# Two-layer cross-attention, one core: the last 26 keys of four heads share one transposed tile, probabilities evicted by pair, places worked out anew

## The chip, the cores and the metric

The kernel runs on one core of a Trainium2 chip. The core has TensorE (PE in the rows), VectorE (DVE), ScalarE (ACT), GpSimd (POOL), SyncE (SP), which issues transfers here, and 16 DMA engines. The metric is the device time of one execution in microseconds, as the median of the runs, lower being better. Beside the timed runs there is one execution under the hardware profiler; all rows below are from it.

## The reference, cut to what matters

Tokens are x[2, 2048, 512], and 154 context rows per batch give keys and values. Layer 0 has 8 heads of 64, layer 1 has 16.

```python
# layer 0                                        # H = 512, 8 heads
x = residual + mha(layernorm(x), layernorm(ctx)) # softmax over 154 keys
U = (layernorm(x) @ W_in.T + b_in) @ Bmat        # then a scan over the tokens:
s = silu(s @ A.T) + u_t
x = residual + states @ Cmat + mod
# layer 1                                        # 16 heads, ctx as K and V
q = (x @ Wq + bq); k = (ctx @ Wk + bk); v = (ctx @ Wv + bv)
scores = where(mask == 0, -inf, q k^T / 8)
out = softmax(scores) v                          # per head
x = layernorm(out @ Wo + bo + x) * gamma + beta
```

## The kernel before, in words

Each layer runs a loop over 16 blocks of 256 tokens, written out in full. A block holds two tiles of 128 tokens, and heads go in pairs: 4 pairs per block in layer 0, 8 in layer 1. Operands are split into a high and a low part and each product is three matmuls (`product`, L176 to L178). Between the two loops a stage of its own runs the scan and prepares the keys and values of layer 1; the change does not touch it.

What each engine does is a list of items of a kind, a number and a tile, made by `places`. Each kind has an offset in the tables `UNIT`, `PAIR`, `QUAD`, `TILE`, `DONE`, in units of one tile of one pair; all items are sorted by it, and every engine walks the sorted list and takes its own kinds. So the tables set the order on every engine, and semaphores alone set the time. The kinds that matter here, for a pair n:

- Q (TensorE, L176 to L178): 12 matmuls of 256 columns make the queries of a block; QE (ScalarE) and QL (VectorE) evict them as high and low.
- S (TensorE): 3 matmuls of 308 columns per tile give the scores of both heads; M (VectorE) takes the row minimum, E (ScalarE, L1067) the exponentials with their sums, NR (VectorE) the inverses, NP (GpSimd, L1184 and L1188) the scaled probabilities `normed`. 128 keys of each head fill a 128-wide chunk each; the last 26 keys of both heads, written twice, lie in a third chunk.
- PT (TensorE, L994): three transposes of 128 columns per tile into PSUM bank `PT[nth % 2]`. PH (ScalarE, L1050) evicts 128x384 as the high part, PL (VectorE, L1130) the low part, once per tile.
- PV (TensorE): 8 matmuls of 256 columns, six in `product` and two for the third chunk (L1004, L1005). OH (ScalarE, L1057) and OL (VectorE, L1107) evict the result to `cat`.
- WO (TensorE): for four pairs and each of the two tiles, 4 times 3 matmuls of 512 columns into the one bank `W`. RD (VectorE, L1142) adds it to the residual and so frees the bank for the next tile.
- XT, YT (TensorE, L958): four transposes per tile of the input, and in layer 0 of the normalised output, with XH, XL, YH, YL as evictions. U (layer 0) and SS (layer 1) are small products.
- RN, RP, RQ, RS, RT, ST finish a tile: statistics, scale, shift, store.

Of the eight PSUM banks two hold scores, two are `PT`, one is `W`, and three (`G`) go round among Q, XT, YT, SS, U and PV. A user of such a bank first waits until the user three before it has been drained (`free`, from the table `DRAINED`).

Of the kernel before, what the change touches and what calls it, by code (L numbers as in the profile page):

```python
# [103 lines left out]
TILE = (dict(XT=(-8.5, -7.9), XH=(-8, -7.7), XL=(-7.9, -7.8), LD=(-16.7, -15.5), LN=(-14.2, -11.5), LP=(-11.5, -10.5), LR=(2.7, 4.3), BI=(6.7, 9.6)),
        dict(XT=(-8.7, -8.3), XH=(-8.4, -8.1), XL=(-8, -7.7), LD=(-16.3, -15), SS=(-13.6, -10.6), SD=(-13.8, -10.5), BI=(-3.8, -1.7)))
DONE = (dict(RN=0.1, RP=0.55, RQ=1.25, RS=2.95, YT=2.3, YH=2.8, YL=3, ST=3, U=4.7, UE=5.6),
        dict(RN=0.6, RP=-0.25, RQ=2.25, RS=2.45, RT=4.35, ST=6))
# [1138 lines left out]
```

## Time and profile before

| what | us |
|---|---|
| median of 3 timed runs | 1308.55 (1308.46 to 1311.33) |
| the profiled execution | 1309.96 |
| its span in the trace | 1308.2 |
| TensorE busy in the span | 1237.4 (95%) |
| VectorE, ScalarE, GpSimd busy | 882.0 (67%), 743.4 (57%), 756.8 (58%) |

The span runs from the first to the last instruction of the trace; the profiled execution has 1.8 us more around it. The loop of layer 0 lies at about 73 to 481 us, that of layer 1 at about 573 to 1308. A matmul's row gives a start and a modelled end: matmuls overlap, so what one costs is the distance from its start to the next one's start, not its duration. A row of the timeline with x3 merges three instructions, and its duration runs from the first start to the last end.

### The profile page before, as it was taken

The page shows a single profiled execution, that of the slowest core. Times are in us where ns is not written, and L with a number is a line of the kernel's source. Part 1 is how long each engine was busy: PE and PEld are TensorE (multiplying, and loading weights), DVE is VectorE, ACT ScalarE, POOL GpSimd, SP SyncE. Part 2 cuts the span into 40 slices and gives each one's busy share as a digit, 9 for nine tenths or more (in the row PEclk, how much of TensorE's full clock was granted, in tenths as well). Part 3 has the DMA queues.
Part 4 walks back from the last instruction along what each step waited for, and adds up shares of the span by engine and source line. Part 5 has one row for each costly group of instructions (what it writes and reads, how often), then busy time and mean ns, then how long its engine had stood idle before and what let it go on. Part 6 is the DMA issues. An engine that isn't in the chain of part 4 may idle for free.

```text
span 1308.2 us, 27774 instructions
## 1 busy us (share of the span) xinstructions
PE 1237.4 (95%) x8395; PEld 1101.0 (84%) x8395; DVE 882.0 (67%) x2882; ACT 743.4 (57%) x2560; POOL 756.8 (58%) x1432
## 2 busy tenths in 40 slices
PE   5869999999999958979999999999999999999996
PEld 3559999999999944449999999999999999999995
DVE  6557777777777621667767767777677677677764
ACT  2447666666666624317566656655666565666662
POOL 5047887887887850004466556645664665466556
PEclk9979999999999978989999999999999999999999
DMA  7033222122121122520011001002100110011000
GB/s 232 1 129 114 66 65 70 61 66 81 50 67 64 49 69 77 103 65 2 1 34 34 10 26 34 26 9 57 49 10 25 34 34 10 26 34 34 10 9 33
DMA packets 44160, 64.32 MB, mean 49 GB/s; under 512 B 14213, under 2 KB 16517, under 8 KB 44013
## 3 DMA queue, kind: packets, MB, share of 16 engines
q1 hardware_dynamic: 38348, 60.32, 15.5%
q10 hardware_dynamic: 5665, 2.22, 0.7%
q8 instruction: 70, 1.15, 0.4%
q14 instruction: 77, 0.63, 0.2%
HBM read 44.49 MB, written 18.04 MB: 48 GB/s over the span
## 4 chain that ended last, share of the span: by engine, by line
PE 55%; POOL 0%; DVE 0%; DMA 0%; ACT 0%; POOLq 0%; issue 0%; SPq 0%
PE bank L176 14%; PE bank L178 14%; PE bank L177 14%; PE bank L994 6%; PE bank L965 2%; PE bank L1005 1%; PE bank L1004 1%; PE bank L958 1%; DMA ring_l<-x_dram 0%; DVE ring_l L1142 0%; POOLq L222 0%; ACT L1067 0%; POOL ring_l L1209 0%; POOL ring_l L1213 0%; ACT probs_l L1067 0%
## 5 line engine op out<-in xcount | busy, mean ns | idle before, releaser
L1184 POOL TENSOR_TENSOR normed_l<-probs_l,inv_l 128x256 f32<-128x256 f32 x384 | 236.4, 616 | 353.2 <-DVE inv_l L1126 347.4
L1067 ACT ACTIVATE probs_l<-bank,least_l 128x154 f32<-128x154 f32 x768 | 291.5, 391 | 6.7 <-DVE least_l L1114 3.3
L1050 ACT ACTIVATE probsT_high_l<-bank 128x384 fp32r<-128x384 f32 x384 | 189.2, 493 | 145.2 <-PE bank L994 144.2
L1130 DVE TENSOR_TENSOR probsT_low_l<-bank,probsT_high_l 128x384 fp32r<-128x384 f32 x384 | 211.4, 550 | 45.7 <-ACT probsT_high_l L1050 44.7
L176 PE MATMUL bank<-xT_high_l,wq_high 128*128 128x256 f32 x768 | 232.8, 303 | 3.7 <-DVE xT_low_l L1099 3.7
L178 PE MATMUL bank<-xT_high_l,wq_low 128*128 128x256 f32 x768 | 217.1, 283 | 0.0
L177 PE MATMUL bank<-xT_low_l,wq_high 128*128 128x256 f32 x768 | 217.0, 283 | 0.0
L1119 DVE CUSTOM_DVE_ANT_0 bank<-bank,mask 128x154 f32<-128x154 f32 x512 | 152.2, 339 | 66.7 <-PE bank L178 66.7
L994 PE MATMUL bank<-ident,normed_l 128*128 128x128 f32 x1152 | 188.1, 272 | 0.0
L176 PE MATMUL bank<-wo_high,catT_high_l 128*128 128x512 f32 x384 | 161.2, 420 | 2.5 <-DVE ring_l L1142 2.5
L994 PEld LDWEIGHTS bank<-ident,normed_l 128*128 128x128 f32 x1152 | 144.5, 140 | 20.4
L1067 ACT ACTIVATION_READ_ACCUMULATOR probs_l<-bank,least_l 128x1 f32 x768 | 159.6, 208 | 0.0
L1057 ACT ACTIVATE catT_high_l<-bank 128x256 fp32r<-128x256 f32 x192 | 74.2, 387 | 144.0 <-PE bank L1005 124.4
L176 PEld LDWEIGHTS bank<-xT_high_l,wq_high 128*128 128x128 f32 x768 | 146.6, 191 | 10.2 <-issue 6.5
L178 PE MATMUL bank<-wo_high,catT_low_l 128*128 128x512 f32 x384 | 151.7, 395 | 0.0
L177 PEld LDWEIGHTS bank<-xT_low_l,wq_high 128*128 128x128 f32 x768 | 146.9, 191 | 5.5 <-issue 3.6
L177 PE MATMUL bank<-wo_low,catT_high_l 128*128 128x512 f32 x384 | 151.3, 394 | 0.0
L178 PEld LDWEIGHTS bank<-xT_high_l,wq_low 128*128 128x128 f32 x768 | 146.4, 191 | 0.0
L1188 POOL TENSOR_TENSOR normed_l<-probs_l,inv_l 128x104 f32<-128x104 f32 x384 | 139.3, 363 | 0.0
L1045 ACT ACTIVATE qT_high_l<-bank,nbq 128x256 fp32r<-128x256 f32 x192 | 91.2, 475 | 83.5 <-PE bank L178 83.5
L176 PE MATMUL bank<-kbd,qT_high_l 128*128 128x308 f32 x384 | 136.3, 355 | 1.5 <-ACT probs_l L1067 1.5
L1177 POOL TENSOR_TENSOR ring_l<-ring_l,bo 128x512 f32<-128x512 f32 x64 | 82.6, 1291 | 83.8 <-PE bank L958 83.8
(194 smaller groups left out, 2977.9 us busy)
## 6 DMA issues: line engine op xcount, KB each, us to landing
fresh_l<-in_x_dram SPq DMA_DIRECT2D x32, 256.0 KB, 2.7
ring_l<-in_x_dram SPq DMA_DIRECT2D x32, 256.0 KB, 2.9
x_dram<-out_l SPq DMA_DIRECT2D x32, 256.0 KB, 2.0
ring_l<-x_dram SPq DMA_DIRECT2D x32, 256.0 KB, 2.8
y_dram<-ring_l SPq DMA_DIRECT2D x32, 256.0 KB, 2.0
room<-in_W_qkv_dram SPq DMA_DIRECT2D x3, 1024.0 KB, 14.0
room<-in_Wk_dram SPq DMA_DIRECT2D x1, 2048.0 KB, 7.9
room<-in_Wv_dram SPq DMA_DIRECT2D x1, 2048.0 KB, 7.7
```

The lines of the kernel that those rows point to most:

```text
L176: nc.tensor.matmul(out, sh, mh, start=start, stop=False)
L177: nc.tensor.matmul(out, sh, ml, start=False, stop=False)
L178: return nc.tensor.matmul(out, sl, mh, start=False, stop=stop)
L994: last = nc.tensor.transpose(PT[it.nth % 2][:, P * c:P * c + P], normed[:, side, P * c:P * c + P], ident[:])
L1045: nc.scalar.activation(qt[0][:, n % QUERIES, :], bank_of["Q", n, 0][:, 0:BLOCK], ACT.Identity, bias=l["nbq"][:, u:u + 1]).then_inc(s["q_hi ...
L1050: nc.scalar.activation(pt[0][:, n % 2, :, P * j:P * j + P], by_chunk(PT[it.nth % 2], 3), ACT.Copy).then_inc(s["pt_high"], 1)
L1067: last = nc.scalar.activation(probs[:, it.nth % PROBS, SECOND * h:SECOND * h + KEYS], S[it.nth % 2][:, KEYS * h:KEYS * h + KEYS], ACT.Exp, ...
L1119: last = nc.vector.tensor_tensor_reduce(out=cols, in0=cols, in1=l["mask"][:, batch_of(block_of(n)), :], scale=1.0, scalar=NO_KEY, op0=ALU. ...
L1130: nc.vector.tensor_tensor(low, by_chunk(PT[it.nth % 2], 3), high.bitcast(F32), ALU.subtract).then_inc(s["pt_split"], 1)
L1177: nc.gpsimd.tensor_tensor(x, x, l["bo"][:], ALU.add).then_inc(s["bias_added"], 1)
L1184: nc.gpsimd.tensor_tensor(y[:, 0:2 * P].rearrange("p (h k) -> p h k", h=2), mains, by.unsqueeze(2).to_broadcast([P, 2, MAIN]), ALU.mult)
L1188: nc.gpsimd.tensor_tensor(twice, rest.unsqueeze(1).to_broadcast([P, 2, 2, REM]), by.unsqueeze(1).unsqueeze(3).to_broadcast([P, 2, 2, REM]) ...
```

## The change

Per pair and tile only the two full chunks are transposed (PT: two transposes). The last 26 keys of the two heads are written once by NP, into a tile `rest_normed` that is shared by two neighbouring pairs (a duo: four heads at partitions 0, 32, 64, 96 after the transposition). A new kind PR transposes it, once per tile and duo, into a bank of the group `G`. Four ScalarE copies of 64x256 (RH) evict it as high, each half written to both halves of the partitions, and two VectorE instructions of 64x256 (RL) give the low part. PH and PL now run once per pair, on 128x512. PV of both pairs of a duo waits for RL, and its last matmul uses 64 partitions (`v[0:HD]`). All offsets are new, with a table `DUO` for PR, RH, RL, PV, OH, OL.

```diff
 UNITS = TILES
 GROUP = KC
-PROBS, NORMED, QUERIES, CATS, RINGS = 4, 3, 3, 6, (4, 6)
-DRAINED = dict(Q="Q_drained", XT="x_split", YT="y_split", SS="SS_drained", U="U_drained", PV="O_split")
+PROBS, NORMED, QUERIES, CATS, RINGS, PTS, RESTS = 4, 3, 3, 6, (4, 6), (2, 2), 2
+DRAINED = dict(Q="Q_drained", XT="x_split", YT="y_split", SS="SS_drained", U="U_drained", PV="O_split", PR="rest_split")
...
-UNIT = (dict(S=-3.3, M=-3.1, E=-2.2, NR=-2.2, NP=-2.1, PT=-0.2, PH=0.4, PL=0.5),
-        dict(S=-3.3, M=-2.9, E=-2.5, NR=-1.5, NP=-2.7, PT=0.2, PH=0.1, PL=0.8))
-PAIR = (dict(Q=-6.8, QE=-6, QL=-6, PV=2.4, OH=2.9, OL=3.3),
-        dict(Q=-6.5, QE=-6, QL=-5.8, PV=3, OH=2.9, OL=3.8))
-QUAD = (dict(WO=3, each=0.9, RD=6.3),
-        dict(WO=2, each=0.9, RD=4.9))
...
+UNIT = (dict(S=-3.4, M=-2.9, E=-2.3, NR=-2.2, NP=-2.3, PT=-0.4),
+        dict(S=-3.5, M=-2.9, E=-2.4, NR=-1.6, NP=-3.4, PT=-0.2))
+PAIR = (dict(Q=-6.7, QE=-5.8, QL=-6, PH=1.4, PL=1.2),
+        dict(Q=-6.6, QE=-5.6, QL=-5.7, PH=1.3, PL=2))
+DUO = (dict(PR=2.9, RH=3.6, RL=3.6, PV=(4, 5.3), OH=(4.6, 6.1), OL=(4.4, 5.9)),
+       dict(PR=3.1, RH=3.1, RL=3.9, PV=(4.6, 5.1), OH=(5.1, 5.8), OL=(5.4, 6.2)))
+QUAD = (dict(WO=4.1, each=1.1, RD=7.7),
+        dict(WO=3.5, each=0.9, RD=6.4))
...
+        if k % 2 == 0:
+            for kind, off in DUO[layer].items():
+                for j in range(1 if kind in ("PR", "RH", "RL") else 2):
+                    add(at + (off[j] if isinstance(off, (tuple, list)) else off), kind, k // 2, j)
...
-    pt = [sb(name(f"probsT_{x}"), [P, 2, 3, BLOCK], F32R) for x in ("high", "low")]
+    pts = PTS[layer]
+    pt = [sb(name(f"probsT_{x}"), [P, pts, 2, BLOCK], F32R) for x in ("high", "low")]
+    rest = [sb(name(f"rest_probsT_{x}"), [P, RESTS, 2, BLOCK], F32R) for x in ("high", "low")]
+    nrest = sb(name("rest_normed"), [P, RESTS, TILES, P], F32)
...
             elif it.kind == "PT":
                 side = it.nth % NORMED
                 pe.wait_ge(s["probs_normed"], it.nth + 1)
-                after(pe, s["pt_split"], it.nth - 1)
-                for c in range(3):
-                    last = nc.tensor.transpose(PT[it.nth % 2][:, P * c:P * c + P], normed[:, side, P * c:P * c + P], ident[:])
+                if j == 0:
+                    after(pe, s["pt_split"], n - 1)
+                for e in range(2):
+                    col = BLOCK * e + P * j
+                    last = nc.tensor.transpose(PT[n % 2][:, col:col + P], normed[:, side, P * e:P * e + P], ident[:])
                 last.then_inc(s["pt_filled"], 1)
+            elif it.kind == "PR":
+                bank = free(it)
+                pe.wait_ge(s["probs_normed"], 2 * TILES * (n + 1))
+                for t in range(TILES):
+                    last = nc.tensor.transpose(bank[:, P * t:P * t + P], nrest[:, n % RESTS, t, :], ident[:])
+                last.then_inc(s["rest_filled"], 1)
...
+                k = 2 * n + j
                 bank = free(it)[:, 0:BLOCK]
-                v = l["v"][:, batch_of(block_of(n)), n % per_block, :]
-                high, low = (x[:, n % 2] for x in pt)
-                pe.wait_ge(s["pt_split"], TILES * (n + 1))
+                v = l["v"][:, batch_of(block_of(k)), k % per_block, :]
+                high, low = (x[:, k % pts] for x in pt)
+                pe.wait_ge(s["pt_split"], k + 1)
+                pe.wait_ge(s["rest_split"], n + 1)
                 for e in range(2):
                     vh, vl = (v[:, first + HD * e:first + HD * e + P] for first in (0, V_LOW))
                     product(nc, bank, (vh, vl), (high[:, e, :], low[:, e, :]), start=(e == 0), stop=False)
-                nc.tensor.matmul(bank, v[:, V_REST:V_REST + P], high[:, 2, :], start=False, stop=False)
-                nc.tensor.matmul(bank, v[:, V_REST:V_REST + P], low[:, 2, :], start=False, stop=True).then_inc(s["pv_done"], 1)
+                high, low = (x[:, n % RESTS, j, :] for x in rest)
+                nc.tensor.matmul(bank, v[:, V_REST:V_REST + P], high, start=False, stop=False)
+                nc.tensor.matmul(bank, v[0:HD, V_REST:V_REST + P], low[0:HD, :], start=False, stop=True).then_inc(s["pv_done"], 1)
...
-                act.wait_ge(s["pt_filled"], it.nth + 1)
-                after(act, s["pv_done"], n - 1)
-                nc.scalar.activation(pt[0][:, n % 2, :, P * j:P * j + P], by_chunk(PT[it.nth % 2], 3), ACT.Copy).then_inc(
+                act.wait_ge(s["pt_filled"], TILES * (n + 1))
+                after(act, s["pv_done"], n - pts + 1)
+                nc.scalar.activation(pt[0][:, n % pts].rearrange("p e c -> p (e c)"), PT[n % 2][:], ACT.Copy).then_inc(
                     s["pt_high"], 1)
+            elif it.kind == "RH":
+                act.wait_ge(s["rest_filled"], n + 1)
+                after(act, s["pv_done"], 2 * (n - RESTS + 1))
+                for o in range(2):
+                    for again in range(2):
+                        last = nc.scalar.activation(rest[0][HD * again:HD * again + HD, n % RESTS, o, :],
+                                                    bank_of["PR", n, 0][HD * o:HD * o + HD, 0:BLOCK], ACT.Copy)
+                last.then_inc(s["rest_high"], 1)
...
+                k = 2 * n + j
+                act.wait_ge(s["pv_done"], k + 1)
+                if k >= CATS:
+                    h, c = divmod(k - CATS, GROUP)
...
+                dve.wait_ge(s["rest_high"], n + 1)
+                for o in range(2):
+                    rows = slice(HD * o, HD * o + HD)
+                    last = nc.vector.tensor_tensor(rest[1][0:HD, n % RESTS, o, :], bank_of["PR", n, 0][rows, 0:BLOCK],
+                                                   rest[0][rows, n % RESTS, o, :].bitcast(F32), ALU.subtract)
+                last.then_inc(s["rest_split"], 1)
...
-                high, low = (x[:, n % 2, :, P * j:P * j + P] for x in pt)
-                dve.wait_ge(s["pt_high"], it.nth + 1)
-                nc.vector.tensor_tensor(low, by_chunk(PT[it.nth % 2], 3), high.bitcast(F32), ALU.subtract).then_inc(s["pt_split"], 1)
+                high, low = (x[:, n % pts].rearrange("p e c -> p (e c)") for x in pt)
+                dve.wait_ge(s["pt_high"], n + 1)
+                nc.vector.tensor_tensor(low, PT[n % 2][:], high.bitcast(F32), ALU.subtract).then_inc(s["pt_split"], 1)
...
-                rest = x.rearrange("p (h k) -> p h k", h=2)[:, :, MAIN:KEYS]
-                twice = y[:, 2 * P:3 * P].rearrange("p (c h k) -> p c h k", c=2, h=2)[:, :, :, 0:REM]
-                nc.gpsimd.tensor_tensor(twice, rest.unsqueeze(1).to_broadcast([P, 2, 2, REM]),
-                                        by.unsqueeze(1).unsqueeze(3).to_broadcast([P, 2, 2, REM]), ALU.mult).then_inc(
+                tail = x.rearrange("p (h k) -> p h k", h=2)[:, :, MAIN:KEYS]
+                after(pool, s["rest_filled"], n // 2 - RESTS + 1)
+                y = nrest[:, n // 2 % RESTS, j, HD * (n % 2):HD * (n % 2) + HD].rearrange("p (h k) -> p h k", h=2)[:, :, 0:REM]
+                nc.gpsimd.tensor_tensor(y, tail, by.unsqueeze(2).to_broadcast([P, 2, REM]), ALU.mult).then_inc(
                     s["probs_normed"], 1)
```

Left out are the tables `TILE` and `DONE` (new offsets of the same kinds), the names of semaphores, and OL, which reads `cat` and the bank by pair as OH does. Transposes per duo: 12 before (4 times 3), 10 after (4 times 2, and 2 for PR).

**Layer 0, TensorE, where PV stands behind the transposes.** Before, a PT of the following pair and then PV of a pair; `pt_split_l0` is the semaphore that PL raises per tile:

```order
L994 MATMUL bank<-ident,normed_l 128x128 [waits pt_split_l0,probs_normed_l0]
L994 MATMUL bank<-ident,normed_l 128x128 x2
L176 MATMUL bank<-probsT_high_l,v 128x256 [waits pt_split_l0,O_split_l0]
L177 MATMUL bank<-probsT_low_l,v 128x256
L178 MATMUL bank<-probsT_high_l,v 128x256
L176 MATMUL bank<-probsT_high_l,v 128x256
L177 MATMUL bank<-probsT_low_l,v 128x256
L178 MATMUL bank<-probsT_high_l,v 128x256
L1004 MATMUL bank<-probsT_high_l,v 128x256
L1005 MATMUL bank<-probsT_low_l,v 128x256
```

After, from the last PT of a pair over S and PR to the first matmul of the next Q:

```order
L1007 MATMUL bank<-ident,normed_l 128x128 [waits probs_normed_l0]
L1007 MATMUL bank<-ident,normed_l 128x128
L182 MATMUL bank<-kbd,qT_high_l 128x308 [waits exp_done_l0,Q_drained_l0]
L183 MATMUL bank<-kbd,qT_high_l 128x308
L184 MATMUL bank<-kbd,qT_low_l 128x308
L1013 MATMUL bank<-ident,rest_normed_l 128x128 [waits probs_normed_l0,O_split_l0]
L1013 MATMUL bank<-ident,rest_normed_l 128x128
L182 MATMUL bank<-xT_high_l,wq_high 128x256 [waits x_split_l0,Q_drained_l0]
```

and, behind the other 11 matmuls of that Q, up to the first matmul of PV of the same duo:

```order
L182 MATMUL bank<-wo_high,catT_high_l 128x512 [waits O_split_l0]
L183 MATMUL bank<-wo_low,catT_high_l 128x512
L184 MATMUL bank<-wo_high,catT_low_l 128x512
L1007 MATMUL bank<-ident,normed_l 128x128 [waits pt_split_l0,probs_normed_l0]
L1007 MATMUL bank<-ident,normed_l 128x128
L182 MATMUL bank<-kbd,qT_high_l 128x308 [waits exp_done_l0]
L183 MATMUL bank<-kbd,qT_high_l 128x308
L184 MATMUL bank<-kbd,qT_low_l 128x308
L182 MATMUL bank<-probsT_high_l,v 128x256 [waits rest_split_l0,pt_split_l0,y_split_l0]
```

PV now waits for `rest_split_l0`, which RL raises, and between PR and PV stand one Q, one WO step, one PT and one S. In the block's other duo the same list has one XT (four transposes) more. In layer 1 two WO steps and two S stand there.

**Layer 0, ScalarE, at the same place.** Before, from an eviction of the output's transposes (L1040) to the next queries:

```order
L1040 ACTIVATE yT_high_l<-bank 128x4x128 [waits U_filled_l0,YT_filled_l0]
L1050 ACTIVATE probsT_high_l<-bank 128x3x128 [waits pv_done_l0,pt_filled_l0]
L1067 ACTIVATE probs_l,sums_l<-bank,least_l 128x154 [waits probs_normed_l0,least_ready_l0]
L1067 ACTIVATE probs_l,sums_l<-bank,least_l 128x154
L1045 ACTIVATE qT_high_l<-bank,nbq 128x256 [waits scores_ready_l0,Q_filled_l0]
```

After; L1062 is that eviction, L1072 is PH and L1079 are the four copies of RH:

```order
L1062 ACTIVATE yT_high_l<-bank 128x4x128 [waits U_filled_l0,YT_filled_l0]
L1098 ACTIVATE probs_l,sums_l<-bank,least_l 128x154 [waits probs_normed_l0,least_ready_l0]
L1098 ACTIVATE probs_l,sums_l<-bank,least_l 128x154
L1072 ACTIVATE probsT_high_l<-bank 128x512 [waits pv_done_l0,pt_filled_l0]
L1079 ACTIVATE rest_probsT_high_l<-bank 64x256 [waits pv_done_l0,rest_filled_l0]
L1079 ACTIVATE rest_probsT_high_l<-bank 64x256 x3
```

PH stands directly ahead of RH, and both behind a YH and an E.

**Layer 1, TensorE, the end of the program.** Before, the last PT, two WO steps and the last PV:

```order
L994 MATMUL bank<-ident,normed_l 128x128 [waits pt_split_l1,probs_normed_l1]
L994 MATMUL bank<-ident,normed_l 128x128 x2
L176 MATMUL bank<-wo_high,catT_high_l 128x512 [waits O_split_l1]
L177 MATMUL bank<-wo_low,catT_high_l 128x512
L178 MATMUL bank<-wo_high,catT_low_l 128x512
L176 MATMUL bank<-wo_high,catT_high_l 128x512 [waits O_split_l1]
L177 MATMUL bank<-wo_low,catT_high_l 128x512
L178 MATMUL bank<-wo_high,catT_low_l 128x512
L176 MATMUL bank<-probsT_high_l,v 128x256 [waits pt_split_l1,O_split_l1]
```

After, the last PR, two WO steps and the first of the two last PV:

```order
L1013 MATMUL bank<-ident,rest_normed_l 128x128 [waits probs_normed_l1,rest_split_l1]
L1013 MATMUL bank<-ident,rest_normed_l 128x128
L182 MATMUL bank<-wo_high,catT_high_l 128x512 [waits O_split_l1,W_drained_l1]
L183 MATMUL bank<-wo_low,catT_high_l 128x512
L184 MATMUL bank<-wo_high,catT_low_l 128x512
L182 MATMUL bank<-wo_high,catT_high_l 128x512 [waits O_split_l1]
L183 MATMUL bank<-wo_low,catT_high_l 128x512
L184 MATMUL bank<-wo_high,catT_low_l 128x512
L182 MATMUL bank<-probsT_high_l,v 128x256 [waits rest_split_l1,pt_split_l1,O_split_l1]
```

Before, the two WO steps ahead of the last PV finish a tile, and the next tile's WO (with its wait for `W_drained_l1`) stands behind PV. Now both last PVs come ahead of those steps, and the next tile's WO follows with nothing between; WO in the first rows after PR now waits for `W_drained_l1` too, with one PT and PR ahead of it.

## Rows read from the trace of the kernel before

**Rows 1.** The page: busy time by engine, and TensorE's granted clock in 40 slices.
```profile
PE 1237.4 (95%) x8395; PEld 1101.0 (84%) x8395; DVE 882.0 (67%) x2882; ACT 743.4 (57%) x2560; POOL 756.8 (58%) x1432
...
PEclk9979999999999978989999999999999999999999
```

**Rows 2.** Busy time in a stretch of each layer: PE, PEld, DVE, ACT, POOL, clock, DMA.
```profile
150.00:400.00 250.00, 250.00 (x1863) 237.32 (x1861) 188.83 (x478) 161.33 (x550) 200.60 (x409) 1.00 0.23 69
600.00:900.00 300.00, 299.94 (x2131) 277.73 (x2130) 213.12 (x835) 184.10 (x664) 169.14 (x315) 1.00 0.08 24
```

**Rows 3.** Timeline of TensorE in layer 0: start, duration, line, out<-in.
```profile
301.27 0.49 PE L994 MATMUL bank<-ident,normed_l 128*128 128x128 f32 x3
...
301.72 0.28 PE L177 MATMUL bank<-probsT_low_l,v 128*128 128x256 f32 x1
...
302.42 0.28 PE L1005 MATMUL bank<-probsT_low_l,v 128*128 128x256 f32 x1
302.54 0.30 PE L176 MATMUL bank<-kbd,qT_high_l 128*128 128x308 f32 x1
...
302.96 0.49 PE L994 MATMUL bank<-ident,normed_l 128*128 128x128 f32 x3
303.21 0.48 PE L176 MATMUL bank<-wo_high,catT_high_l 128*128 128x512 f32 x1
303.53 0.40 PE L177 MATMUL bank<-wo_low,catT_high_l 128*128 128x512 f32 x1
303.76 0.40 PE L178 MATMUL bank<-wo_high,catT_low_l 128*128 128x512 f32 x1
...
307.79 0.60 PE L958 MATMUL bank<-ident,yn_l 128*128 128x128 f32 x4
308.14 0.39 PE L176 MATMUL bank<-kbd,qT_high_l 128*128 128x308 f32 x1
308.37 0.30 PE L177 MATMUL bank<-kbd,qT_high_l 128*128 128x308 f32 x1
```

**Rows 4.** Timeline of TensorE between the loops: a transpose of 64 partitions.
```profile
501.80 0.46 PE L302 MATMUL bank<-ident,cx 64*128 64x64 f32 x4
```

**Rows 5.** Groups by form: out<-in xcount, busy us, mean ns, idle before.
```profile
L994 PE MATMUL bank<-ident,normed_l 128*128 128x128 f32 x1152 | 188.1, 272 | 0.0
...
L1050 ACT ACTIVATE probsT_high_l<-bank 128x384 fp32r<-128x384 f32 x384 | 189.2, 493 | 145.2 <-PE bank L994 144.2
...
L1057 ACT ACTIVATE catT_high_l<-bank 128x256 fp32r<-128x256 f32 x192 | 74.2, 387 | 144.0 <-PE bank L1005 124.4 <-PE bank L178 19.1
L1036 ACT ACTIVATE xT_high_l<-bank 128x512 fp32r<-128x512 f32 x64 | 38.2, 598 | 61.7 <-PE bank L958 51.2 <-PE bank L178 10.4
...
L1107 DVE TENSOR_TENSOR catT_low_l<-bank,catT_high_l 128x256 fp32r<-128x256 f32 x192 | 80.3, 418 | 61.0 <-ACT catT_high_l L1057 60.5
```

**Rows 6.** Timeline near the end of layer 1: from transposes over ScalarE to VectorE.
```profile
1288.27 0.49 PE L994 MATMUL bank<-ident,normed_l 128*128 128x128 f32 x3
1288.47 0.38 ACT L1057 ACTIVATE catT_high_l<-bank 128x256 fp32r<-128x256 f32 x1 [1.15 <-PE bank L1005]
...
1288.80 0.49 ACT L1050 ACTIVATE probsT_high_l<-bank 128x384 fp32r<-128x384 f32 x1
...
1289.32 0.56 DVE L1130 TENSOR_TENSOR probsT_low_l<-bank,probsT_high_l 128x384 fp32r<-128x384 f32 x1
```

**Rows 7.** Timeline of ScalarE in layer 0: PH, an E, and what follows.
```profile
301.80 0.49 ACT L1050 ACTIVATE probsT_high_l<-bank 128x384 fp32r<-128x384 f32 x1 [0.98 <-PE bank L994]
302.19 0.39 ACT L1067 ACTIVATE probs_l<-bank,least_l 128x154 f32<-128x154 f32 x1
...
302.91 0.39 ACT L1057 ACTIVATE catT_high_l<-bank 128x256 fp32r<-128x256 f32 x1
```

**Rows 8.** Timeline of TensorE at the last WO steps, around RD.
```profile
1293.61 0.39 PE L178 MATMUL bank<-wo_high,catT_low_l 128*128 128x512 f32 x1
1294.79 0.50 PE L176 MATMUL bank<-wo_high,catT_high_l 128*128 128x512 f32 x1 [0.78 <-DVE ring_l L1142]
```

More of the change, by code:

```diff
@@ L94, in __init__ @@
         self.nth, self.bank, self.before = 0, None, None
-UNIT = (dict(S=-3.3, M=-3.1, E=-2.2, NR=-2.2, NP=-2.1, PT=-0.2, PH=0.4, PL=0.5),
-        dict(S=-3.3, M=-2.9, E=-2.5, NR=-1.5, NP=-2.7, PT=0.2, PH=0.1, PL=0.8))
-PAIR = (dict(Q=-6.8, QE=-6, QL=-6, PV=2.4, OH=2.9, OL=3.3),
-        dict(Q=-6.5, QE=-6, QL=-5.8, PV=3, OH=2.9, OL=3.8))
-QUAD = (dict(WO=3, each=0.9, RD=6.3),
-        dict(WO=2, each=0.9, RD=4.9))
[L104 to L107, printed above, removed]
+UNIT = (dict(S=-3.4, M=-2.9, E=-2.3, NR=-2.2, NP=-2.3, PT=-0.4),
[6 more added lines that the diff above has]
+        dict(WO=3.5, each=0.9, RD=6.4))
+TILE = (dict(XT=(-8.5, -7.6), XH=(-8, -7.7), XL=(-7.8, -7.8), LD=(-14.4, -12.9), LN=(-13.8, -9.9), LP=(-11.5, -9.2), LR=(2.8, 3.6), BI=(5.1, 8.8)),
+        dict(XT=(-8.7, -8.2), XH=(-8.6, -7.6), XL=(-8, -7.3), LD=(-17.1, -14.2), SS=(-13.3, -11), SD=(-13.4, -10.3), BI=(-5.3, -3.6)))
+DONE = (dict(RN=0.1, RP=0.25, RQ=0.65, RS=1.25, YT=2.3, YH=2.7, YL=2.9, ST=3, U=4.9, UE=6.1),
+        dict(RN=1, RP=0.15, RQ=1.75, RS=2.15, RT=3.85, ST=5.8))
 def places(layer):
@@ L892, in run_layer @@
     s = {x: sem(name(x)) for x in (
-        "pads", "gain_in", "tile_step", "tile_stats", "tile_rstd", "tile_normed", "bias_added", "SS_filled", "SS_drained",
+        "pads", "bias_added",
         "XT_filled", "x_high", "x_split", "Q_filled", "q_high", "Q_drained", "scores_ready", "least_ready", "exp_done",
-        "inverses", "probs_normed", "pt_filled", "pt_high", "pt_split", "pv_done", "O_high", "O_split",
-        "W_part", "W_drained", "out_step", "out_stats", "out_rstd", "out_normed", "out_pool", "out_ready",
-        "YT_filled", "y_high", "y_split", "U_filled", "U_drained")}
+        "inverses", "probs_normed", "pt_filled", "pt_high", "pt_split", "rest_filled", "rest_high", "rest_split", "pv_done", "O_high", "O_split",
+        "W_part", "W_drained", "out_step", "out_stats", "out_rstd", "out_normed", "out_ready")}
+    s |= {x: sem(name(x)) for x in ((
+        "tile_step", "tile_stats", "tile_rstd", "tile_normed", "YT_filled", "y_high", "y_split", "U_filled", "U_drained")
+        if layer == 0 else ("gain_in", "SS_filled", "SS_drained", "out_pool"))}
     items = places(layer)
@@ L1074, in _ @@
     def _(dve):
-        nc.vector.memset(normed[:], 0.0).then_inc(s["pads"], 1)
+        nc.vector.memset(nrest[:], 0.0).then_inc(s["pads"], 1)
         for row, col, value in ((0, 0, 0.0), (0, 1, EPS), (1, 0, -1.0), (1, 1, -0.5)):
@@ L1104, in _ @@
             elif it.kind == "OL":
-                high, low = (x[:, n % CATS, :] for x in cat)
+                k = 2 * n + j
+                high, low = (x[:, k % CATS, :] for x in cat)
                 dve.wait_ge(s["O_high"], it.nth + 1)
-                nc.vector.tensor_tensor(low, bank_of["PV", n, 0][:, 0:BLOCK], high.bitcast(F32), ALU.subtract).then_inc(
+                nc.vector.tensor_tensor(low, bank_of["PV", n, j][:, 0:BLOCK], high.bitcast(F32), ALU.subtract).then_inc(
                     s["O_split"], 1)
+            elif it.kind == "RL":
+                dve.wait_ge(s["rest_high"], n + 1)
[4 more added lines that the diff above has]
+                last.then_inc(s["rest_split"], 1)
             elif it.kind == "M":
```

7 lines of the change are left out of this document (2 added, 5 removed).

## Prediction, made before the changed kernel was run

> **What bounds the kernel now.** I read the page first. TensorE is busy for 95% of the span, the others for 57 to 67%, and its granted clock is at the full level, 2.4 GHz, in nearly every slice [rows 1]. The table of stretches says it more sharply: 250.0 of 250 us in layer 0 and 299.9 of 300 us in layer 1, at clock 1.00 [rows 2]. Asked for what TensorE waited for, the view of waits gives no entry between 150 and 455 us, nor between 600 and 1290. But a matmul's end is modelled and overlaps the next start, so short waits could hide; the test is the distance between starts. In layer 0 six matmuls of 256 columns take 302.42 - 301.72 = 0.70 us, 0.117 each; three of 308 columns take 0.42, 0.14 each; one of 512 columns 0.23 [rows 3]. All over both loops the same forms stand at these distances. So TensorE is bound by its own instructions, and the end moves one for one with what they take, as long as nothing else makes it wait.
>
> **The transposes.** A transpose lasts 272 ns in its row [rows 5], but that is not its price. Three merged last 0.49 us and four 0.60, so one follows the other after (0.49 - 0.27)/2 = 0.109 and (0.60 - 0.27)/3 = 0.109 us. What a group costs, with what it does to the matmul behind it: from the start of three to the second matmul behind is 301.72 - 301.27 = 0.45, less 0.117 is 0.333; ahead of a WO 303.53 - 302.96 = 0.57, less 0.23 is 0.34; four ahead of an S take 308.37 - 307.79 = 0.58, less 0.14 is 0.44 [rows 3]. So a group is 0.109 for each transpose and about 0.008 of its own. Per duo the change has 10 instead of 12 transposes and 5 groups instead of 4: -2 x 0.109 + 0.008 = -0.21 us. There are 32 duos in layer 0 (16 blocks of 2) and 64 in layer 1: 96 x -0.21 = **-20.2 us**. Bounds: from 0.34 and 0.44 a slope of 0.10 and 0.04 for a group, -0.16 x 96 = -15.4; with groups free, -0.22 x 96 = -21.1.
>
> The Trainium skill (TensorE: Matmul & The Clock Gate, Part 4) puts a transpose at about 275 ns within a kernel and says the full clock does not engage for it. The row's duration of 272 ns is that figure; by it 192 transposes would be 53 us. The distances of 0.109 and the clock of 1.00 in stretches full of transposes speak for a fifth of a microsecond per duo instead.
>
> **The 64-partition matmul** has the same 256 columns. The only near row of this trace with 64 partitions, four transposes of 64 columns, takes (0.46 - 0.28)/3 = 0.06 each [rows 4], what half of 0.109 would be, so nothing extra shows. I take 0. A penalty of 0.05 us on 192 of them would be +9.6 us; a gain has no row that speaks for it.
>
> **ScalarE, VectorE, GpSimd.** On ScalarE 384 evictions of 128x384 (189.2 us) go; 192 of 128x512 at 598 ns (115 us) and 384 of 64x256, taken as the 387 ns of 128x256, (149 us) come [rows 5]: +74 us, from 743 to about 818, 63% of the span. VectorE gives four of 0.56 and takes two of about 0.70 (0.56 plus the step from 256 to 384 columns, 0.42 to 0.56) and two of 0.42 per duo [rows 5, 6]: 2.24 for 2.24. GpSimd writes half as many rest elements. No engine but TensorE comes near its limit; these costs lie beside TensorE's work, and count only where TensorE waits for one of them. If that cover were gone, ScalarE's share would be the whole +74.
>
> **The new wait: PV behind PR, RH, RL.** From PR's start: two transposes end after 0.38, and ScalarE starts 0.04 after an end (1288.76 to 1288.80) [rows 6]: 0.42. Four copies: ScalarE starts a queued instruction about 0.10 before the end of the last (301.80 + 0.49 to 302.19) [rows 7], so 3 x 0.29 + 0.39 = 1.26. VectorE starts 0.03 later (1289.29 to 1289.32) [rows 6], RL takes 2 x 0.42 and 0.03, and TensorE, taken as slow to start as ScalarE, 0.04: 2.62 us in all, if ScalarE is free. TensorE's own work from PR to the first PV in layer 0 is PR 0.22, Q 1.40, WO 0.70, PT 0.22, S 0.42: 2.96 us. Slack 0.3.
>
> But PH stands ahead of RH on ScalarE, behind E and a YH. Counting TensorE backwards, the YT starts at 0.22 + 0.70 + 0.42 + 0.44 = 1.78 before PR, so YH starts at about -1.14, E at -0.64, PH at +0.08 (E takes 302.91 - 302.19 = 0.72) [rows 7] and RH at 0.58 instead of 0.42. Then RL ends at 2.74, and PV can start at 2.78 against 2.96. That is a slack of 0.18 in 16 of the duos of layer 0, and of 0.6 in the 16 with an XT between. In layer 1 a WO and an S more (1.12) give TensorE 4.08 against 2.62. I take 0.06 us for 16 duos from the scatter of such a small margin: **+1.0 us**. Bounds: 0, and 0.3 in each of the 32 duos of layer 0 (ScalarE without any overlap adds 3 x 0.10 to the copies and 0.2 ahead of them, 0.3 past the slack), +9.6.
>
> What queues behind the wait: everything on TensorE, so all of it moves. Behind RH on ScalarE stand E and QE; S two pairs on and the next Q wait for them after some 2 us more work, so a late RH does not reach them first. Bank waits: PR goes through the three rotating banks; its successor three users on is an XT or PV at least 3.2 us later, when RL is done at 2.7. W: each tile's first WO needs RD behind it; in both loops at least PV or Q stands between.
>
> **The ends of the loops.** There no Q and S are left as cover. Layer 1: W's hand-over with nothing between costs 1294.79 - 1293.61 - 0.23 = 0.95 [rows 8]. The WO behind the last PR has only a PT and PR (0.44) as cover: +0.5. Then two WO steps (1.4): 0.22 + 0.5 + 1.4 = 2.1 against 2.62: +0.5. The next tile's WO stood behind PV (8 x 0.117 = 0.94, all of the 0.95) and now has nothing: +0.95. In all +1.95. Layer 0: between PR and PV only one WO step, 0.92, and PH directly ahead of RH (0.2 to 0.7), so RL is through at 2.86: +1.95. Later rows there keep their order. **+3.9 us**; bounds +2 and +6. The fills at the loops' starts keep their order but for one PT in layer 0 that goes ahead of one S (0.42); its NP was ready at about that time. 0, at most +0.5.
>
> **Sum.** -20.2 + 1.0 + 3.9 = -15.3. The profiled execution is 1309.96 (span 1308.2), so 1294.7 for such a one; it stands 1.4 above the median of the runs, and on the median 1308.55 - 15.3 = **1293.2 us**.
>
> **Rivals.**
> - Waits at PV all over layer 0. For it: a slack of 0.2 to 0.3 us that rests on 0.10 of overlap; against it: half of the duos have an XT more. 32 x 0.3 = 9.6 in place of 1.0: 1301.8. A penalty of a new group or of the 64-partition matmul ends at the same place: 96 x 0.05, or 192 x 0.05, gives 1298 to 1303.
> - Better than the sum: no wait in the loops, groups free, half of the ends: -21.1 + 2 = 1289.5.
> - Slower. VectorE in layer 0: RL stands behind NR, M and PL, and that engine is at 189 of 250 us [rows 2]. If one instruction of 0.7 us or more that waited on something else stood ahead of it in each duo, RL would be 0.87 late, 0.69 past the slack: 32 x 0.69 = 22, so 1308.55 - 20.2 + 3.9 + 22 = 1314. It decides from 0.18 + 0.63 = 0.8 us of lateness in layer 0 (16.3 + 3.9 over 32 duos); spread over both layers it would take 0.21 us of wait in all 96, for which layer 1 would have to be 1.65 late. My count backwards has VectorE through at 1.6, before RH ends at 1.8, which speaks against it.
> - A transpose at its full duration: 192 x 0.272 = 52 us, 1308.55 - 52 + 4.9 = 1261. The distances of 0.109 in every group speak against it. The Trainium skill (TensorE: Matmul & The Clock Gate, Part 4), cited above, would have it so.
> - That the transposes don't go: the order shows them gone, so none.
>
> **How the numbers follow.** The forecast, 1290 to 1297, has 0.50; waits in layer 0 or a group's or small matmul's penalty, 1297 to 1304.6, 0.27; better than the sum 0.10 (0.01 of it for the full duration); a wash 0.07; slower 0.06. Within 0.3% (1304.6 to 1312.5) is about what a measurement of this kernel cannot tell from no change. Faster 0.87, same 0.07, slower 0.06. The range of 8 in 10 goes from 1287 to 1302.5.
>
> **What the changed profile would show.** Transposes 960 for PT and PR in place of 1152; their distances still 0.109 and a group of two at about 0.23. The waits of TensorE: short ones on RL (`rest_probsT_low`) at PV, only in layer 0, summing to 0 to 3 us, and about 2 us of idle at the end of each loop. RH at about 0.29 us from start to start. Stretches of a loop still filled to the last microsecond by TensorE, and a block of layer 1 shorter by 4 x 0.21 = 0.8 us. Wrong would be: idle of 0.2 us or more at PV in most duos, RH copies that take more than 0.39 each, a longer distance around the 64-partition matmul, or a group of two above 0.27.

## The result, and the profile after

| | before | after |
|---|---|---|
| median of the runs | 1309.79 us (4 runs, 1308.46 to 1311.33) | 1382.76 us (4 runs, 1381.78 to 1386.8) |
| profiled execution, its span | 1309.96, 1308.2 us | 1381.78, 1380.0 us |

The ratio is 1.0563, 95% interval 1.0543 to 1.0583: the change made the kernel 73 us slower, where 1293.2 was forecast.

The page of the kernel after, busy time by engine and the granted clock, the answer to [rows 1]:

```profile
PE 1299.7 (94%) x8203; PEld 1105.2 (80%) x8203; DVE 881.2 (64%) x2882; ACT 821.0 (59%) x2752; POOL 727.4 (53%) x1432
...
PEclk9979999999999988989999999999999999999999
```

TensorE has 192 instructions less and is busy 62 us longer, at the same granted clock. Its steady stretches are filled as before, the answer to [rows 2]:

```profile
150.00:400.00 250.00, 250.00 (x1729) 224.61 (x1728) 179.89 (x450) 168.45 (x559) 186.10 (x390) 1.00 0.21 64
```

In 250 us of layer 0 it now gets through 1729 instructions where it got through 1863. No wait for another engine shows, so some of its own instructions take more. The groups by form say which (x is the count; then busy us and the mean in ns):

```profile
L1007 PE MATMUL bank<-ident,normed_l 128*128 128x128 f32 x768 | 150.4, 277 | 0.0
L1027 PE MATMUL bank<-rest_probsT_low_l,v 64*128 64x256 f32 x192 | 73.8, 384 | 0.0
L1026 PE MATMUL bank<-rest_probsT_high_l,v 128*128 128x256 f32 x192 | 53.4, 278 | 0.0
L1013 PE MATMUL bank<-ident,rest_normed_l 128*128 128x128 f32 x192 | 36.6, 272 | 0.0
```

The transposes are as forecast, 768 and 192, at 277 and 272 ns against 272 before. The 64-partition matmul of L1027 lasts 384 ns, the full one beside it 278. As before, durations overlap and the distance between starts is the price. The timeline of TensorE around one PV of layer 1 (start, duration), which answers to the PV of [rows 3]:

```profile
909.90 0.28 PE L184 MATMUL bank<-probsT_high_l,v 128*128 128x256 f32 x1
910.01 0.28 PE L1026 MATMUL bank<-rest_probsT_high_l,v 128*128 128x256 f32 x1
910.22 0.39 PE L1027 MATMUL bank<-rest_probsT_low_l,v 64*128 64x256 f32 x1
910.54 0.44 PE L1007 MATMUL bank<-ident,normed_l 128*128 128x128 f32 x2
```

The first two starts are 0.11 apart, and so are PV's others (0.117 each). Then 0.21 to the 64-partition matmul (+0.09) and 0.32 to what stands behind it (+0.20), and the first instruction behind it is held too: where a WO follows, its first matmul takes 0.34 to the next start instead of 0.24 (+0.10):

```profile
899.78 0.39 PE L1027 MATMUL bank<-rest_probsT_low_l,v 64*128 64x256 f32 x1
900.10 0.50 PE L182 MATMUL bank<-wo_high,catT_high_l 128*128 128x512 f32 x1
900.44 0.40 PE L183 MATMUL bank<-wo_low,catT_high_l 128*128 128x512 f32 x1
```

That is some 0.38 us for each of 192, 73 us. The queue of weight loads at the same place shows the form of it:

```profile
909.90 0.19 PEld L1026 LDWEIGHTS bank<-rest_probsT_high_l,v 128*128 128x128 f32 x1
910.22 0.18 PEld L1027 LDWEIGHTS bank<-rest_probsT_low_l,v 64*128 64x128 f32 x1
910.54 0.20 PEld L1007 LDWEIGHTS bank<-ident,normed_l 128*128 128x128 f32 x2
```

The weights of L1026 load at 909.90, one matmul ahead of its own start at 910.01. Those of L1027 load at 910.22 and those of the next instruction at 910.54, each no earlier than its own matmul. On the way into the 64-partition form and on the way out of it nothing is overlapped.

### The profile page after: what moved, and what is told of

It is laid out like the page before. It is cut to its first block, busy times and chain, and to the rows that moved or that the text cites. A ratio compares the mean times of both kernels' runs of the same rounds, so it can differ in the third digit from the quotient of the medians.

```text
span 1380.0 us, 27390 instructions
## 1 busy us (share of the span) xinstructions
PE 1299.7 (94%) x8203; PEld 1105.2 (80%) x8203; DVE 881.2 (64%) x2882; ACT 821.0 (59%) x2752; POOL 727.4 (53%) x1432
## 4 chain that ended last, share of the span: by engine, by line
PE 54%; ACT 1%; POOL 1%; DVE 0%; issue 0%; POOLq 0%; ACTq 0%; DVEq 0%
PE bank L182 14%; PE bank L184 13%; PE bank L183 13%; PE bank L1007 5%; PE bank L1027 3%; PE bank L976 2%; PE bank L1026 1%; PE bank L969 1%; PE bank L1013 1%; ACT rest_probsT_high_l L1079 0%; ACT probs_l L1098 0%; POOL ring_l L1248 0%; DVE rest_probsT_low_l L1145 0%; POOL ring_l L1238 0%; DVE ring_l L1181 0%
## 5 line engine op out<-in xcount | busy, mean ns | idle before, releaser
L182 PE MATMUL bank<-xT_high_l,wq_high 128*128 128x256 f32 x768 | 228.6, 298 | 4.2 <-DVE xT_low_l L1130 4.2
L182 PE MATMUL bank<-wo_high,catT_high_l 128*128 128x512 f32 x384 | 175.3, 457 | 3.8 <-DVE ring_l L1181 3.8
L1079 ACT ACTIVATE rest_probsT_high_l<-bank 64x256 fp32r<-64x256 f32 x384 | 145.1, 378 | 32.1 <-PE bank L1013 28.7
L1098 ACT ACTIVATION_READ_ACCUMULATOR probs_l<-bank,least_l 128x1 f32 x768 | 154.6, 201 | 0.0
L1007 PE MATMUL bank<-ident,normed_l 128*128 128x128 f32 x768 | 150.4, 277 | 0.0
L1169 DVE TENSOR_TENSOR probsT_low_l<-bank,probsT_high_l 128x512 fp32r<-128x512 f32 x192 | 132.2, 689 | 7.8 <-ACT probsT_high_l L1072 1.6
L182 PE MATMUL bank<-kbd,qT_high_l 128*128 128x308 f32 x384 | 128.6, 335 | 2.1 <-ACT probs_l L1098 1.9
L182 PE MATMUL bank<-probsT_high_l,v 128*128 128x256 f32 x384 | 119.6, 312 | 9.3 <-DVE rest_probsT_low_l L1145 9.3
L1007 PEld LDWEIGHTS bank<-ident,normed_l 128*128 128x128 f32 x768 | 100.7, 141 | 33.5 <-issue 8.1
L1139 DVE TENSOR_TENSOR catT_low_l<-bank,catT_high_l 128x256 fp32r<-128x256 f32 x192 | 80.8, 421 | 72.8 <-ACT catT_high_l L1088 72.5
```

The source lines that it names most:

```text
L182: nc.tensor.matmul(out, sh, mh, start=start, stop=False)
L1007: last = nc.tensor.transpose(PT[n % 2][:, col:col + P], normed[:, side, P * e:P * e + P], ident[:])
L1079: last = nc.scalar.activation(rest[0][HD * again:HD * again + HD, n % RESTS, o, :], bank_of["PR", n, 0][HD * o:HD * o + HD, 0:BLOCK], ACT. ...
L1098: last = nc.scalar.activation(probs[:, it.nth % PROBS, SECOND * h:SECOND * h + KEYS], S[it.nth % 2][:, KEYS * h:KEYS * h + KEYS], ACT.Exp, ...
L1139: nc.vector.tensor_tensor(low, bank_of["PV", n, j][:, 0:BLOCK], high.bitcast(F32), ALU.subtract).then_inc(s["O_split"], 1)
L1169: nc.vector.tensor_tensor(low, PT[n % 2][:], high.bitcast(F32), ALU.subtract).then_inc(s["pt_split"], 1)
```

## The experiments

The first three kernels ask two things: is the 64-partition matmul the whole of it, and is its price that of the instruction or of going from one form to the other and back? Each is compared with the kernel before, measured anew beside it; that is the second time in each line.

**e1: full rows.**

```
- matmul(bank, v[0:HD, V_REST:V_REST + P], low[0:HD, :], ...)
+ matmul(bank, v[:, V_REST:V_REST + P], low, ...)
+ nc.vector.memset(rest[1][HD:P].bitcast(F32), 0.0)     # rows 64 to 127, once
```

> The changed kernel with its last matmul of PV on all 128 partitions again; partitions 64 to 127 of the low rest tile are zero, so the product is the same. Theory A: the 64-partition matmul empties TensorE going in and coming out. In the changed kernel's trace it stretches the matmul ahead of it from 0.12 to 0.21, takes 0.32 itself and adds 0.11 to the one behind, about 0.38 us for each of 192: 73 us. This kernel should take 1306 to 1313, with rows of 0.12 there. Theory B: TensorE waits at PV for the chain of PR, RH and RL: the time stays above 1370. The prediction's other terms, if all were right, give 1293.

Measured: 1313.07 us (10 runs, 1311.07 to 1313.76) against 1310.13, ratio 1.0021 (1.0012 to 1.0031). 70 us of the 73 are gone. PV's end at the same kind of place on TensorE is back at 0.12 us a matmul:

```profile
892.74 0.28 PE L1027 MATMUL bank<-rest_probsT_high_l,v 128*128 128x256 f32 x1
892.86 0.28 PE L1028 MATMUL bank<-rest_probsT_low_l,v 128*128 128x256 f32 x1
892.98 0.38 PE L1008 MATMUL bank<-ident,normed_l 128*128 128x128 f32 x2
...
893.32 0.28 PE L183 MATMUL bank<-probsT_low_l,v 128*128 128x256 f32 x1
```

The group of two transposes costs what was forecast: 893.32 - 892.98 = 0.34, less 0.117, is 0.22. But the 15 us that the rest of the change was to gain are not there; e4 to e8 ask why.

**e2: the kernel before, with that one matmul cut to 64 partitions.** Its rest tile holds the probabilities twice; the cut leaves out the product of the low halves.

```
- matmul(bank, v[:, V_REST:V_REST + P], low[:, 2, :], ...)
+ matmul(bank, v[0:HD, V_REST:V_REST + P], low[0:HD, 2, :], ...)
```

> The kernel before, with nothing but its last matmul of PV cut to 64 partitions (this leaves out the product of low values and low probabilities). Theory A: 192 times 0.38 to 0.40 us more, 1380 to 1387, with the same three stretched distances. Theory B: nothing of the new chain is in it, so it stays at 1309 to 1311.

Measured: 1379.07 us (4 runs) against 1310.13, ratio 1.0526 (1.0508 to 1.0544). This one line alone costs 69 us, 0.36 for each matmul.

**e3: the same 64-partition matmul issued as two of 128 columns, one behind the other.** It leaves out the same product.

> As the run before, but the 64-partition matmul issued as two of 128 columns in a row. Theory A, the cost is in going from 128 partitions to 64 and back: within 8 us of the run before, since the pair still goes in once and comes out once. Theory A2, every 64-partition matmul exposes its own weight load: the second one adds 0.2 us or more, 38 us or more above the run before.

Measured: 1387.52 us (4 runs), 8.4 over e2 or 0.044 us for each further matmul. Had each 64-partition matmul its own exposed load, the second would have cost as much as the first. TensorE in layer 0 of e3:

```profile
305.13 0.28 PE L1004 MATMUL bank<-probsT_high_l,v 128*128 128x256 f32 x1
305.34 0.43 PE L1007 MATMUL bank<-probsT_low_l,v 64*128 64x128 f32 x2
305.70 0.41 PE L176 MATMUL bank<-kbd,qT_high_l 128*128 128x308 f32 x1
305.95 0.30 PE L177 MATMUL bank<-kbd,qT_high_l 128*128 128x308 f32 x1
```

So it is the way in (0.21) and out (0.36 for both halves, then 0.25 in place of 0.14) that costs, not the number of instructions in the other form. The Trainium skill (TensorEngine Tiling (Array Packing), Key Properties) says that changing the tiling mode, not just the tile, drains TensorE. If a 64-partition matmul counts as such a mode, which no row here names, the trace agrees, with 0.36 to 0.38 us for one change and the one back.

**e4: rest steps earlier in layer 0.** e1 left a deficit in layer 0, where PV follows the chain PR, RH, RL. The edit on e1 moves the two later steps forward in the order of their engines: `RH=3.6 -> 3.3, RL=3.6 -> 3.15`.

> The full-row kernel of the first experiment (1313.1), with RH ahead of PH and RL ahead of PL in layer 0 (offsets 3.3 and 3.15 for 3.6). Its trace has 0.22 us more than TensorE's work at the first PV of each block of layer 0. Theory C, the queue: RH is late because PH stands ahead of it on ScalarE. Then this wait goes, 16 x 0.22 = 3.5 us: 1309.6. If the chain of PR, RH and RL is too long by itself, the time stays within 1 us of 1313.1.

Measured: 1319.96 us (5 runs) against 1311.25, ratio 1.0077 (1.0063 to 1.009): 8.7 us over the kernel before, where e1 was 2.9 over it, a miss. The wait at PV went and a longer one came elsewhere, in every block. VectorE now stands 1.01 us idle for the copies ahead of RL, and PL, RD, RN and QL queue behind it; XT waits for the bank that QL frees:

```profile
203.52 0.66 PE L969 MATMUL bank<-ident,fresh_l 128*128 128x128 f32 x4 [0.33 <-DVE qT_low_l L1175]
```

A block takes 24.7 us in it, 24.07 in e1. Order alone moves the wait; it doesn't shorten the chain.

**e5: the tile's statistics at their old places in layer 0.** On e1: `LD=(-16.7, -15.5), LN=(-14.2, -11.5), LP=(-11.5, -10.5)`.

> The full-row kernel, with the loads, statistics and scaling of layer 0's input tiles (LD, LN, LP) at the offsets of before. In the first blocks of layer 0 its TensorE waits 1.27 us for the scaled input at XT, 1.27 us for XL behind it, and then runs a Q at half the clock, 1.2 us more. Theory D: GpSimd gets to the second tile's LN and LP later by the new offsets. Then some 3.7 us go: 1309.4. If the late tile comes from something else, no change (1312 to 1314).

Measured: 1315.75 us (5 runs), ratio 1.0035 (1.0021 to 1.0049), a miss. The wait of XT for its tile (1.27 us in e1) has gone, and Q a little later waits the longer; a block of the steady loop takes 24.3 us, 0.2 more than in e1:

```profile
92.45 0.54 PE L182 MATMUL bank<-xT_high_l,wq_high 128*128 128x256 f32 x1 [2.29 <-DVE xT_low_l L1132]
```

**e6: layer 0 wholly as in the kernel before, layer 1 as in e1.**

> Layer 0 wholly as before the change, layer 1 as in the full-row kernel. The loop of layer 0 took 402.4 us before and 413.4 with full rows, that of layer 1 724.8 and 716.9. If the two loops stand apart, this gives 1310.1 - 7.9 = 1302.2 and is faster than both kernels. If layer 1 only gains because layer 0 loses, it stays at 1309 or more.

Measured: 1303.97 us (5 runs, 1303.84 to 1305.38) against 1311.25, ratio 0.995 (0.9936 to 0.9963). It is faster than both kernels by more than the 0.3% bound, and leaves nothing of the computation out. With layer 1's part of the change kept, the gain is there; the deficit lay in layer 0.

**e7: on e6, the second PV of each duo later in layer 1.** `PV=(4.6, 6.3), OH=(5.1, 6.9), OL=(5.4, 7.1)`, which puts the second PV between the WO steps of two tiles.

> The run before, with the second PV of each duo of layer 1 later (6.3 for 5.1, OH 6.9, OL 7.1), so that it stands between the WO steps of two tiles. At the end of layer 1 it then covers W's hand-over, which cost 0.35 and 0.85 us in the full-row kernel. Expected: 1.2 us less, 1301.0. Rival: the next PR or Q now waits for the PSUM bank of that PV; at 0.1 us in each of 64 duos this is 6 us more, 1307.

Measured: 1316.38 us (5 runs), ratio 1.0043 (1.0029 to 1.0057): 12.4 us more than e6. Its rival held, at twice the size it was given. Q behind PR needs the bank of the late PV, and waits once in a block, which takes 44.92 us in place of 43.94:

```profile
817.04 0.39 PE L182 MATMUL bank<-xT_high_l,wq_high 128*128 128x256 f32 x1 [0.75 <-DVE catT_low_l L1141]
```

**e8: a shorter chain.** On e1, RH makes two copies instead of four; the second set of the high rest rows is zero, so the product with the low values is left out.

```
-   for again in range(2):
+   for again in range(1):
```

> The changed kernel with the last PV matmul on all 128 partitions, and the step RH cut from four copies to two (rows 64 to 127 of the high rest tile are zeros: the product of the high probabilities of the last 26 keys' lower block is left out, so the output is not the reference's). Theory (the chain PR, RH, RL, PV is too long for its places): with two copies fewer in the chain RL ends about 0.3 to 0.6 us earlier, the 0.22 us per block at PV in layer 0 goes (16 blocks, 3.5 us) and some 0.5 us each of the eight waits at PV where loops fill and drain (4 us): about 1306 us. Rival (the waits at PV are set by something other than the length of the chain, the ring's order for instance): within 1 us of 1313.

Measured: 1303.14 us (5 runs, 1299.56 to 1304.28) against 1309.52, ratio 0.9946 (0.993 to 0.9962). 9.9 us less than e1 (9.3 when each is taken against its own before; 7.5 were expected), by two copies on an engine that is busy 62% of the span. From its first Q to its last U matmul layer 0 takes 413.8 us in the trace of e1, 403.1 in that of e8 and 402.3 before. So the length of the chain is most of what layer 0 paid for, but not all: with the short one it is level with before, and its share of the transposes' gain, 6.7 us, is still missing. The trace of e8 also flatters it a little. It is a run of 1300.82 us at a mean granted clock of 0.981; the three slowest of the five, the median among them, had 0.973 to 0.975.

## Why the prediction was wrong

**The step that failed** is "The 64-partition matmul has the same 256 columns ... I take 0." It measured +73 us in the kernel after (192 x 0.38; e2 alone +69, e1 takes back 70). It was taken from [rows 4], and from the wrong distance in them: 0.06 us is what one 64-partition transpose takes behind another of its form. The price is at the edges. The rows of before around rows 4 warn of it, without its size:

```profile
501.47 0.39 PE L695 MATMUL bank<-hu,aa 128*64 128x128 f32 x1
...
502.03 0.23 PE L302 MATMUL bank<-ident,cx 64*128 64x64 f32 x1
502.19 0.41 PE L695 MATMUL bank<-hu,aa 128*64 128x128 f32 x1
```

From 501.47 to 501.80 are 0.33 us, while three of these matmuls stood 0.22 apart just before, and from the last of the four transposes to the next matmul 0.16, while the last three transposes stood 0.06 apart. That is 0.1 more at each edge, against 0.38 in all in the loops. Nor do these rows single out the 64 partitions: four full-width transposes at 498.60 stand 0.33 behind the same kind of matmul too, at a granted clock of 0.50. The size comes from the kernel after, e1 and e2 alone. The bound of 0.05 a matmul was made with no row under it, so the range missed as well.

**Transposes, -20.2: right, read in layer 1.** The start of the same two tiles two blocks apart, before and in e1:

```profile
647.32 0.38 PE L958 MATMUL bank<-ident,ring_l 128*128 128x128 f32 x2
736.92 0.38 PE L958 MATMUL bank<-ident,ring_l 128*128 128x128 f32 x2
```

```profile
657.22 0.38 PE L969 MATMUL bank<-ident,ring_l 128*128 128x128 f32 x2
745.10 0.38 PE L969 MATMUL bank<-ident,ring_l 128*128 128x128 f32 x2
```

A block goes from 44.80 to 43.94 us, -0.86; forecast was 4 x -0.21. In the kernel after it is 46.90 (682.84 to 776.64 for two): 46.90 - 43.94 = 2.96, over 8 of the 64-partition matmuls 0.37 each.

**The new wait in layer 0, +1.0: right in its place, 3.5 in size.** The chain in the steady loop of e1, TensorE, then ScalarE, then VectorE:

```profile
236.17 0.38 PE L1014 MATMUL bank<-ident,rest_normed_l 128*128 128x128 f32 x2
...
239.01 0.31 PE L184 MATMUL bank<-kbd,qT_low_l 128*128 128x308 f32 x1
239.29 0.36 PE L182 MATMUL bank<-probsT_high_l,v 128*128 128x256 f32 x1
239.49 0.28 PE L183 MATMUL bank<-probsT_low_l,v 128*128 128x256 f32 x1
```

```profile
236.23 0.60 ACT L1073 ACTIVATE probsT_high_l<-bank 128x512 fp32r<-128x512 f32 x1
236.71 1.55 ACT L1080 ACTIVATE rest_probsT_high_l<-bank 64x256 fp32r<-64x256 f32 x4
```

```profile
238.29 0.86 DVE L1147 TENSOR_TENSOR rest_probsT_low_l<-bank,rest_probsT_high_l 64x256 fp32r<-64x256 f32 x2 [0.55 <-ACT rest_probsT_high_l L1080]
```

RH starts 0.54 after PR (forecast 0.58) and the cover is 2.98 (2.96). But its four copies take 1.55 us, 0.39 from start to start, not 0.29: the overlap of 0.10 that [rows 7] show between other instructions, and that PH and RH have here too (236.23 + 0.60 = 236.83 against 236.71), does not come between copies of this one. RL is through at 239.15 and PV starts 0.14 later, not 0.04. So the chain takes 3.12 us where 2.78 was worked out, PV starts 0.14 late, and its first matmul takes 0.20 instead of 0.117. That is 0.22 in each of 16 blocks: 3.5 us. The view of waits lists none of it between 150 and 400 us, as the modelled end of the matmul ahead covers it.

In e8, with two copies, that wait is away. A start of the same tile two blocks apart in layer 0, in before, e1 and e8:

```profile
196.76 0.49 PE L958 MATMUL bank<-ident,fresh_l 128*128 128x128 f32 x3
245.18 0.49 PE L958 MATMUL bank<-ident,fresh_l 128*128 128x128 f32 x3
```

```profile
180.06 0.44 PE L969 MATMUL bank<-ident,fresh_l 128*128 128x128 f32 x2
228.13 0.44 PE L969 MATMUL bank<-ident,fresh_l 128*128 128x128 f32 x2
```

```profile
197.31 0.38 PE L969 MATMUL bank<-ident,fresh_l 128*128 128x128 f32 x2
244.84 0.49 PE L969 MATMUL bank<-ident,fresh_l 128*128 128x128 f32 x3
```

24.21, 24.03 and 23.77 us a block: with the short chain the transposes give the full 2 x 0.21 in layer 0 too. The 0.26 between e1 and e8 is a little more than the 0.22 at PV: an XT that waits for a bank starts up to 0.08 late in e1 and not in e8.

**The fills, 0: measured about +12.6.** I added what each distance between starts exceeds its normal value by, before and in e1: about +10.4 us at the start of layer 0 (76 to 150 us), +2.2 at that of layer 1; such sums are good to about 1 us. In the fill of layer 0 the first PV starts at 100.58, 1.72 us behind the last matmul of S at 98.86, where 0.14 is normal: a wait of 1.58. Two more PVs, at 109.93 and 120.54, wait 1.39 and 1.83. Two other waits are for a tile's scaled input and its transpose. TensorE in e1, then ScalarE:

```profile
89.84 0.63 PE L969 MATMUL bank<-ident,fresh_l 128*128 128x128 f32 x4 [1.27 <-POOL fresh_l L1210]
92.38 0.49 PE L182 MATMUL bank<-xT_high_l,wq_high 128*128 128x256 f32 x1 [1.27 <-DVE xT_low_l L1132]
...
96.71 0.38 PE L1014 MATMUL bank<-ident,rest_normed_l 128*128 128x128 f32 x2
...
100.58 0.35 PE L182 MATMUL bank<-probsT_high_l,v 128*128 128x256 f32 x1 [1.42 <-DVE rest_probsT_low_l L1147]
```

```profile
96.78 0.39 ACT L1099 ACTIVATE probs_l<-bank,least_l 128x154 f32<-128x154 f32 x1 [1.05 <-DVE least_l L1155]
...
98.00 1.54 ACT L1080 ACTIVATE rest_probsT_high_l<-bank 64x256 fp32r<-64x256 f32 x4
```

The wait of 1.58 comes out of three parts. The steady loop's 0.14 is the first. No WO stands between PR and PV yet, so the cover is 2.29 (96.71 to 99.00) and not 2.98, which is 0.69. And RH starts 1.29 after PR and not 0.54, which is 0.75: the E and PH ahead of it are late, as E waited 1.05 us for the row minimum. At the other two PVs RH starts 1.53 and 1.54 after PR, behind an E that waited 0.94. The prediction looked only at whether the order there changed, and counted the queue ahead of RH for the steady loop alone.

Behind the pause before 92.38 the twelve matmuls of a Q stand 0.21 apart, at a granted clock of 0.57 between 92 and 95 us, the 1.2 GHz level for most of it. In e8 the same two pauses, 1.27 us each, leave the clock at 1.00 and the matmuls 0.11 apart. So this part, 1.2 us for the Q, does not come with every such pause. First e1, then e8:

```profile
92.00:95.00 3.00, 2.62 (x12) 2.65 (x13) 1.44 (x5) 1.26 (x5) 1.69 (x4) 0.57 1.00 408
```

```profile
93.00:96.00 3.00, 2.87 (x24) 2.89 (x25) 1.91 (x6) 1.49 (x6) 1.69 (x4) 1.00 1.01 410
```

The trace of e8 brings this fill, from the first Q on, from +10.4 to +5.4; of these 5 us the three waits at PV give 2.1 and the clock over 1 us. Of the 5.4 that stay, 2.7 are the three waits at PV, as RH still starts 1.53 after PR. What causes the two pauses stays open: e5 moved the statistics, and that only moved the wait.

**The ends, +3.9: measured about +7.** In layer 0 two PVs wait, where the sum had only the later one: they start 1.70 and 2.34 us late, 4.0 in place of 1.95. In layer 1 the three waits of the forecast measure 0.59, 0.77 and 1.02 in place of 0.5, 0.5 and 0.95, and a PV one duo earlier adds 0.61. So the step that failed here is that cover was looked for at the last duo of each loop and not at the one before. The length of the copies is in it too, and e8 shows how much. The two PVs of layer 0, in e1 and in e8:

```profile
453.97 0.36 PE L182 MATMUL bank<-probsT_high_l,v 128*128 128x256 f32 x1 [1.54 <-DVE rest_probsT_low_l L1147]
462.60 0.36 PE L182 MATMUL bank<-probsT_high_l,v 128*128 128x256 f32 x1 [2.18 <-DVE rest_probsT_low_l L1147]
```

```profile
445.96 0.35 PE L182 MATMUL bank<-probsT_high_l,v 128*128 128x256 f32 x1 [0.77 <-DVE rest_probsT_low_l L1148]
453.81 0.36 PE L182 MATMUL bank<-probsT_high_l,v 128*128 128x256 f32 x1 [1.41 <-DVE rest_probsT_low_l L1148]
```

Both waits are 0.77 shorter, which is two copies of 0.39.

In all, for e1: -20.2 + 3.5 + 12.6 + 7 = +2.9, and +2.9 measured; that they meet so closely is luck, as the sums are good to about 1 us each. With the switch of form taken out, the prediction's -15.3 would still have been 18 us too low, more than half of it in the fill of layer 0. Of the rivals, "waits at PV all over layer 0" and "a penalty of the 64-partition matmul" named the right places, the second at an eighth of its price.

## What to carry to other kernels

Price an instruction of a new form by its edges: the distance into it from another form and out of it again, not the distance within a row of its own kind. Here a lone matmul over half the rows cost 0.38 us more than one over all rows with zeros in half of them, so try padding where the stream is full-width. And when a chain over other engines takes the place of a short one, work out its cover also where the loop fills and drains, for every place and not only the last: the work that hides it is missing there, and the queue ahead of the chain's own steps can be late.

## What the runs showed that was not expected

- One 64-partition matmul in a stream of 128-partition ones costs 0.36 to 0.38 us over its full-width twin; a second one right behind it 0.044 (e2, e3).
- Copies of 64 partitions by 256 columns on ScalarE follow each other after 0.39 us, without the 0.10 of overlap that other pairs of instructions show there. Why is open.
- TensorE lost 0.22 us a block in a stretch where its busy share was 250.00 of 250 us and the view of waits was empty; only the distances between starts showed it.
- In the fill of layer 0 pauses of 1.27 us were followed by a granted clock of 0.57 in the trace of e1, and the same pauses by 1.00 in that of e8.
